# A one-core decoder layer: the first and last batches' instruction order written out call by call, and the routing done in three parts

## The edit

Steps 1 to 3 keep `step(t)`. What came before them and after them is now one written-out list of calls per engine, and the ring's order is written out with it. In these lists:

- At the start, ScalarE calls `logarithms(0, 0..2)` ahead of `head_lengths(1)`; the statistics of x and of the context are calls of their own, the context's in four pieces between other work.
- For the last batch, queries and latent keys are copied on ScalarE, maxima come in an early and a late half with a transpose each, and the scores alternate between the bank pairs `psS` and `psC`.
- Routing runs on parts of 12, 2 and 2 token tiles. Tiles 0 to 11 are compared with each other while the last batch's scores run; the parts that come later are compared with the earlier ones by `order_later`. Routing's scratch moves from E to the unit heads' stack, and its result is summed in the same PSUM bank, which leaves the ring for that.
- Expert 0's first two blocks follow among the last ranking matmuls, its other blocks after them; before, the first two were among the sixteen and the others behind.
- Many waits stay only for the batches that are named in them. The constant `1 + pi/2` is folded into the logarithm's scale.

```diff
-FIRST, LAST = -3, 11
+LAST = NB - 1
+PARTS = ((0, 12), (12, 14), (14, 16))
...
 # ScalarE
-            load_inv_std(slice(0, 2), 1)
+            act.wait_ge(x_var_ready, 1)
+            inv_std_of(slice(0, 2), x_rs_ready)
...
+            head_lengths(0)
+            x_inv_std()
+            logarithms(0, 0)
+            logarithms(0, 1)
+            logarithms(0, 2)
+            head_lengths(1)
+            logarithms(0, 3)
+            context_inv_std()
...
-            for t in range(FIRST, LAST):
+            for t in range(1, 4):
                 step(t)
...
+            last_queries(1)
+            last_queries(0)
+            last_keys(1)
+            last_keys(0)
+            inverse_sums(6, 1)
+            top_row(0, 0, "prA0")
+            value_tiles(7, 0)
+            top_row(0, 1, "prA1")
+            top_row(0, 2, "prA2")
+            value_tiles(7, 1)
+            last_scores_exp(0)
+            last_scores_exp(1)
...
 # VectorE: the ranking of all tiles before
-            for j in range(NT):
-                r = j % 4
-                if j >= 4:
-                    dve.wait_ge(g_used, j - 3)
-                pj = r16[:, 1, j:j + 1]
-                own = prow[:, j * P:(j + 1) * P]
-                dve.scalar_tensor_tensor(eqd[:, j % 2, :], own, pj, tri, ALU.is_equal, ALU.mult)
-                if j > 0:
-                    dve.tensor_scalar(G[:, r, 0:j * P], prow[:, 0:j * P], pj, None, ALU.is_lt)
-                if j < NT - 1:
-                    dve.tensor_scalar(G[:, r, (j + 1) * P:NT * P], prow[:, (j + 1) * P:NT * P], pj, None, ALU.is_le)
-                dve.drain()
-                dve.scalar_tensor_tensor(G[:, r, j * P:(j + 1) * P], own, pj, eqd[:, j % 2, :], ALU.is_lt, ALU.add)\
-                   .then_inc(g_ready, 1)
-            dve.wait_ge(rank_done, 1)
...
+            def order_later(i, tiles, first):
...
+                for k, j in enumerate(tiles):
+                    last = dve.tensor_scalar(G[:, i % 4, 2 * k * P:2 * (k + 1) * P], prow[:, first * P:(first + 2) * P],
+                                             pm[:, j:j + 1], None, ALU.is_le)
+                last.then_inc(g_ready, 1)
...
+            order_tile(10, 10, 12)
+            values_normed(7, 0)
+            top_probability(1)
+            order_tile(11, 11, 12)
+            top_expert(1)
+            values_normed(7, 1)
+            order_later(12, range(0, 8), 12)
+            second_residual(7)
+            order_later(13, range(8, 12), 12)
+            token_norm(7)
+            order_tile(14, 12, 14)
+            tokens_turned(7)
+            order_tile(15, 13, 14)
+            router_logits(7)
+            logit_shift(2)
+            top_probability(2)
+            top_expert(2)
+            order_later(16, range(0, 8), 14)
+            order_later(17, range(8, 14), 14)
+            order_tile(18, 14, 16)
+            order_tile(19, 15, 16)
+            destinations()
...
 # TensorE
+            def last_scores(u):
+                if u == 0:
+                    pe.wait_ge(v_stored, 2 * NB)
+                if u in (2, 6, 7):
+                    pe.wait_ge(exps_done, 8 * LAST + u - 1)
+                pair, half = 2 * (u // 4) + u % 2, u // 2 % 2
+                banks, highest = psC if u % 2 else psS, mT if u < 4 else mT2
...
+            def rank_later(i, tiles, first):
+                if i in (3, 4, 5, 6, 7, 16, 17, 18, 19):
+                    pe.wait_ge(g_ready, i + 1)
+                for k, j in enumerate(tiles):
+                    for t in range(2):
+                        mm = pe.matmul(psR[:, first + t, :], G[:, i % 4, (2 * k + t) * P:(2 * k + t + 1) * P], hotb[:, j, :],
+                                       start=False, stop=False, skip_group_check=True)
+                mm.then_inc(g_used, 1)
...
+            rank_tile(19, 15, 16)
+            hidden(2, 1)
+            hidden(2, 2)
+            hidden(2, 3)
+            outputs(0)
+            outputs(1)
+            hidden(3, 0)
+            hidden(3, 1)
+            hidden(3, 2)
+            hidden(3, 3)
+            outputs(2)
+            outputs(3)
```

More of the change, by code:

```diff
@@ L92 @@
 )
-def ring_uses():
-    uses, at = {}, 0
-    for t in range(FIRST, LAST):
[L99 to L106, removed]
+FILLS_AFTER = (
[23 rows of a table added]
+)
+def ring_uses():
+    uses, totals = {}, [0] * RING
+    steps = [(name, t + shift) for t in range(1, 4) for name, shift in FILLS_STEP if 0 <= t + shift < NB]
+    at, banks = 0, RING
+    for use in FILLS_BEFORE + tuple(steps) + FILLS_AFTER:
+        bank = at % banks
+        uses[use] = (bank, totals[bank])
+        totals[bank] += 1
+        at += 1
+        if use == ("mT", LAST):
+            at, banks = 0, 2
+    return uses, totals
+USES, RING_TOTALS = ring_uses()
 def wait(engine, sem, value):
@@ new lines, in _ @@
+            log_angle(3, 0)
+            scores_exp(2, 1)
+            kernel_value(3, 0)
+            scores_exp(2, 2)
+            log_angle(3, 2)
+            token_std(1)
+            scores_exp(2, 3)
+            kernel_value(3, 2)
+            scores_exp(2, 4)
+            scores_exp(2, 5)
+            inverse_sums(2, 0)
+            logarithms(4, 0)
+            logarithms(4, 3)
+            scores_exp(2, 6)
+            logarithms(4, 2)
+            scores_exp(2, 7)
+            latent_std(3)
@@ new lines, in _ @@
+            logarithms(4, 1)
+            head_lengths(6)
+            inverse_sums(2, 1)
+            angle_tables(4)
+            half_tangent(4, 3)
+            half_tangent(4, 0)
+            half_angle(4, 3)
+            half_angle(4, 0)
+            half_tangent(4, 2)
+            value_tiles(3, 0)
+            half_tangent(4, 1)
+            half_angle(4, 2)
+            half_angle(4, 1)
+            log_tables(4)
+            value_tiles(3, 1)
+            log_angle(4, 0)
+            kernel_value(4, 0)
@@ new lines, in _ @@
+            log_angle(4, 3)
+            token_std(2)
+            scores_exp(3, 0)
+            log_angle(4, 2)
+            scores_exp(3, 1)
+            kernel_value(4, 2)
+            scores_exp(3, 2)
+            log_angle(4, 1)
+            scores_exp(3, 3)
+            kernel_value(4, 1)
+            kernel_value(4, 3)
+            scores_exp(3, 4)
+            inverse_sums(3, 0)
+            scores_exp(3, 5)
+            logarithms(5, 2)
+            logarithms(5, 0)
+            scores_exp(3, 6)
@@ new lines, in _ @@
+            logarithms(5, 1)
+            scores_exp(3, 7)
+            logarithms(5, 3)
+            latent_std(4)
+            inverse_sums(3, 1)
+            angle_tables(5)
+            half_tangent(5, 1)
+            half_tangent(5, 0)
+            half_angle(5, 1)
+            half_tangent(5, 2)
+            half_tangent(5, 3)
+            half_angle(5, 2)
+            half_angle(5, 0)
+            half_angle(5, 3)
+            value_tiles(4, 0)
+            log_tables(5)
+            log_angle(5, 0)
@@ new lines, in _ @@
+            log_angle(5, 1)
+            log_angle(5, 2)
+            kernel_value(5, 0)
+            value_tiles(4, 1)
+            head_lengths(7)
+            kernel_value(5, 1)
+            scores_exp(4, 0)
+            kernel_value(5, 2)
+            scores_exp(4, 1)
+            log_angle(5, 3)
+            scores_exp(4, 2)
+            kernel_value(5, 3)
+            scores_exp(4, 3)
+            logarithms(6, 0)
+            scores_exp(4, 4)
+            logarithms(6, 2)
+            scores_exp(4, 5)
@@ new lines, in _ @@
+            token_std(3)
+            logarithms(6, 1)
+            scores_exp(4, 6)
+            inverse_sums(4, 0)
+            scores_exp(4, 7)
+            logarithms(6, 3)
+            latent_std(5)
+            inverse_sums(4, 1)
+            angle_tables(6)
+            half_tangent(6, 0)
+            half_tangent(6, 2)
+            half_tangent(6, 1)
+            half_angle(6, 2)
+            half_tangent(6, 3)
+            half_angle(6, 1)
+            half_angle(6, 3)
+            half_angle(6, 0)
@@ new lines, in _ @@
+            log_tables(6)
+            value_tiles(5, 0)
+            log_angle(6, 1)
+            log_angle(6, 2)
+            log_angle(6, 3)
+            value_tiles(5, 1)
+            kernel_value(6, 3)
+            kernel_value(6, 1)
+            log_angle(6, 0)
+            scores_exp(5, 0)
+            kernel_value(6, 2)
+            scores_exp(5, 1)
+            kernel_value(6, 0)
+            scores_exp(5, 2)
+            scores_exp(5, 3)
+            logarithms(7, 1)
+            scores_exp(5, 4)
@@ new lines, in _ @@
+            token_std(4)
+            logarithms(7, 2)
+            scores_exp(5, 5)
+            logarithms(7, 0)
+            scores_exp(5, 6)
+            inverse_sums(5, 0)
+            latent_std(6)
+            scores_exp(5, 7)
+            logarithms(7, 3)
+            inverse_sums(5, 1)
+            angle_tables(7)
+            half_tangent(7, 2)
+            half_tangent(7, 0)
+            half_angle(7, 2)
```

(326 more changed lines are left out.)

911 lines of the change are left out of this document (743 added, 168 removed), and 27 rows, old and new, of tables (FILLS_AFTER, FILLS_BEFORE).

## What the kernel has to compute

```python
x = x + attn(layernorm(x))        # 16 heads of 8; unit q, k; score = (1 + arccos(q.k)) ** -3.2,
                                  # divided by its row and column sums, then normalised
x = x + xattn(ctx, layernorm(x))  # queries from ctx (8 heads of 64); keys and values from x, with rotary
                                  # positions on the context's keys, softmax over 512 keys
tokens = layernorm(x).reshape(2048, 128)
probs = softmax(tokens @ router_w.T)            # 8 experts
order = lexsort((-top1_prob, top1_idx))         # rank of a token within its expert, by probability
final_e = where(pos_in_group < 320, top1_idx, 0)  # what does not fit goes to expert 0
x = x + sum over e of where(final_e == e, relu(tokens @ W1[e] + b1[e]) @ W2[e] + b2[e], 0)
```

## Where the time went without the edit

| | |
|---|---|
| time, median of 3 runs | 708.19 us |
| profiled execution, its own time | 709.23 us |
| its span | 707.4 us |
| PE busy | 561.7 us (79%) |
| DVE busy | 526.3 us (74%) |
| ACT (ScalarE) busy | 493.7 us (70%) |
| POOL (GpSimd) busy | 202.5 us (29%) |

### Its profile

The page is one execution under the profiler, slowest core; times in us unless marked ns, Lnnn a source line. Parts: engine busy times, 40 slices in busy tenths (PEclk is TensorE's granted clock), DMA queues, the critical chain, the costliest instruction groups (busy, mean ns, idle before and its releaser), DMA issues.

```text
span 707.4 us, 11961 instructions
## 1 busy us (share of the span) xinstructions
PE 561.7 (79%) x4646; PEld 329.3 (47%) x4646; DVE 526.3 (74%) x1128; ACT 493.7 (70%) x410; POOL 202.5 (29%) x169
## 2 busy tenths in 40 slices
PE   2425587699799889979979988997898857896994
PEld 0103143355255455544635544554454435664674
DVE  6796878978998998899898889767665238922441
ACT  1099778999999999999999999999811411112110
POOL 0074056008205603800740550280000000035144
PEclk9855557999999999999999999999998986968898
DMA  8600000000000000000000000000026000003500
GB/s 258 131 0 1 0 1 0 1 1 2 0 2 1 1 1 2 1 1 1 2 0 2 1 1 1 1 2 0 2 68 201 1 1 1 2 32 100 166 18 26
DMA packets 15529, 18.34 MB, mean 26 GB/s; under 512 B 1779, under 2 KB 11305, under 8 KB 15474
## 3 DMA queue, kind: packets, MB, share of 16 engines
q1 hardware_dynamic: 14034, 14.93, 7.4%
q0 software_dynamic: 1440, 2.65, 1.1%
HBM read 11.58 MB, written 6.60 MB: 26 GB/s over the span
## 4 chain that ended last, share of the span: by engine, by line
PE 32%; ACT 30%; DVE 23%; issue 5%; DVEq 4%; POOL 2%; PEld 1%; DMA 1%; SPq 0%; ACTq 0%; POOLq 0%; PEldq 0%
ACT L L455 5%; ACT L L461 5%; ACT L L471 5%; ACT L L477 4%; PE psS L1180 4%; ACT E L403 3%; PE psO L1191 3%; DVE X L677 3%; DVE ncol L705 3%; PE psW L1206 3%; DVE negm L794 2%; ACT X L443 2%; PE psW L1128 2%; PE psW L1046 2%; DVEq L692 2%
## 5 line engine op out<-in xcount | busy, mean ns | idle before, releaser
L352 POOL TENSOR_TENSOR L<-X,L 128x512 f32<-128x512 f32 x128 | 166.6, 1337 | 311.3 <-ACT X L443 311.3
L403 ACT ACTIVATE E<-psS 128x1024 f32<-128x1024 f32 x64 | 65.1, 1016 | 30.7 <-PE psS L1180 30.5
L794 DVE TENSOR_REDUCE negm<-psW 128x1 bf16<-128x512 f32 x128 | 81.6, 682 | 6.1 <-PE psW L1151 6.1
L677 DVE TENSOR_SCALAR X<-psC 128x1024 f32<-128x1024 f32 x64 | 77.8, 1216 | 9.1 <-PE psC L1067 7.1
L705 DVE TENSOR_REDUCE ncol<-L 128x8 f32<-128x2048 f32 x32 | 72.9, 2279 | 7.5 <-ACT L L477 7.4
L1180 PE MATMUL psS<-qf,kf 64*128 64x256 f32 x512 | 69.6, 392 | 0.0
L442 ACT ACTIVATE L<-X 128x2048 f32<-128x2048 f32 x32 | 60.8, 1900 | 5.6 <-PE psW L1078 5.4
L471 ACT ACTIVATE L<-L,cols 128x2048 f32<-128x2048 f32 x32 | 63.9, 1995 | 0.1
L1191 PE MATMUL psO<-E,V 128*32 128x256 f32 x1024 | 61.7, 381 | 0.0
L477 ACT ACTIVATE L<-L 128x2048 f32<-128x2048 f32 x32 | 61.0, 1908 | 0.6
L443 ACT ACTIVATE X<-X 128x2048 f32<-128x2048 f32 x32 | 60.6, 1895 | 0.0
(11 more groups left out here) (197 smaller groups left out, 1010.6 us busy)
## 6 DMA issues: line engine op xcount, KB each, us to landing
x_slots<-aoT SPq DMA_DIRECT2D x1, 2248.8 KB, 13.7
X<-in_w SPq DMA_DIRECT2D x1, 2048.0 KB, 9.8
L<-x_slots SPq DMA_DIRECT2D x7, 257.0 KB, 3.3
out_x<-L SPq DMA_DIRECT2D x4, 256.0 KB, 3.8
tok<-in_x SPq DMA_DIRECT2D x1, 896.0 KB, 6.1
kcs<-in_b SPq DMA_DIRECT2D x1, 512.0 KB, 3.3
L<-x_slots SPq DMA_DIRECT2D x7, 64.2 KB, 3.6
cst_s<-in_cst SPq DMA_DIRECT2D x1, 396.0 KB
```

Of the source, the lines that this page charges most:

```text
L352: last = pool.tensor_tensor(L[:, h, :, :], X[:, h, :, :], L[:, h, :, :], ALU.subtract)
L403: act.activation(E[:, u, :, :, :].rearrange("p h c q -> p h (c q)"), psS[:, :, :], ACT.Exp, scale=XD ** -0.5).then_inc(exps_done, 1)
L677: dve.tensor_scalar(X[:, 4 * g + 2 * pair:4 * g + 2 * pair + 2, :, :].rearrange("p a b c -> p (a b c)"), psC[:, :, :].rearrange("p a b -> ...
L794: dve.tensor_reduce(out=negm[:, k // 2 % 2, at:at + 1], in_=w, op=ALU.max, axis=AX, negate=True).then_inc(read, 1)
```

## A guess before measuring

Up to about 500 us ScalarE was taken to set the pace, after that a chain of waits. The sum was 708.2 - 32 + 5 - 7 - 4 = 670.2 us; predicted 670 us, range 656 to 684 us.

## On the chip

Run time went down by 2.7%.

The changed kernel takes 688.54 us (median of four runs, 687.65 to 689.44), against 708.2 us (706.66 to 708.83) for the kernel before, run beside it: a ratio of 0.9726, with a 95% interval of 0.9702 to 0.9749. The profiled execution took 687.72 us, its span is 685.9 us. The range of the forecast, 656 to 684 us, does not hold the time.

The account below looks back on a forecast made before the run.

Parts of the forecast that it names:

- 16 us in place of 48.4, or 32 less: First reduction over all logits to first scatter: probabilities and transpose 6 us, four ordering steps 7.5, destinations 2.5.
- 5 us lost net: Last batch: moved comparison tiles cost TensorE time, DVE's share falls in idle time, bank pairs return some waits; 5 us lost.
- 7 us gained at the start, kept because ScalarE is the limit afterwards: Start: of ScalarE's 24.7 us of square-sum waits, the 8.8 us one gets three pairs of logarithms ahead; 7 us gained.
- 4 us gained from the rewritten order of batches 4 to 7: Middle of the kernel, batches 4 to 7: the rewritten order of calls was to gain 4 us.
- strongest way to end slower: Batches 4 to 7: fixed order starves ScalarE by an eighth over some 320 us, 40 us lost, 716 us; slower 0.03.
- The scatter, the seven routed experts and the output stay: End of the kernel, behind the routing: scatter, seven routed experts and output were to stay, with no term in the sum.

## Review

### Why the prediction was right about the routing and 18.5 us too low

The main cause of the gain: routing was taken off the end. Once all logits were there, the kernel before took 48.4 us to the first scatter (580.66 to 629.07 us), in which DVE built sixteen comparison tiles 1.95 us apart; the changed kernel takes 13.8 us (585.36 to 599.12 us), 34.6 us less. With the new end alone (routing in parts, the last scores in two bank pairs and expert 0 behind the ranking), under the old start and old steps, the kernel took 693.33 us against 709.46; the routing without the rest of that end was not run. The main causes why no more than 19.7 us of it arrived: the rewritten order of steps 4 to 7 (the forecast's batches 4 to 7) costs 8.4 us, and expert 0's products, moved behind the ranking, hold up the routed experts by 9.0 us. With the old order put back for steps 4 to 7 the kernel took 680.15 us, with expert 0's second product left out 679.51, with both 671.34.

Point by point:

- **"16 us in place of 48.4, or 32 less", the tail of the routing: right in size.** Two tiles' probabilities, four ordering steps and the destinations took 3.2, 7.5 and 3.1 us by the trace, 13.8 in all, where the forecast had 6, 7.5 and 2.5 (its four steps of 1.95 us make 7.8, a slip without weight). But 8.9 of the 34.6 us less were expert 0's products, which stood between the last ranking matmuls of the kernel before; they were not saved, only moved, and the last point shows where to. No run moved them alone.
- **"5 us lost net" for the moved tiles: about right, but on another engine.** I took DVE's share to be free, since it was busy only 4.46 of 20 us there, and TensorE for the engine without room. It was DVE that came on the chain. From 553 to 574 us it works through comparison tiles, and the last batch's normed values, which stand behind them in its list, come late; TensorE waited 2.3 us for the first of them. From the end of the last score exponential to the last residual 12.5 us passed (565.44 to 577.94), 7.65 before (567.77 to 575.42). From that residual to the last logits it was 7.3 us, 5.1 before. The eight last exponentials, now in two bank pairs, were through in 18.1 us in place of 22.0. That is 4.9 + 2.2 - 3.9 = 3.2 us lost.
- **"7 us gained at the start, kept because ScalarE is the limit afterwards": too large, and for the wrong wait.** The forecast took the 8.8 us wait for square sums to be the one that the logarithms would fill. That one stayed, and the other, of 15.9 us, went, with 12.3 us of new waits for the cosines in its place. ScalarE then reached the tanh tables of batch 1 7.8 us earlier (100.74 against 108.57 us). With the new start alone the kernel took 706.79 against 709.46 us, a ratio of 0.9952 (0.9912 to 0.9992), which is 3.4 us; under the new end, the kernels with the new and the old start took 688.01 and 693.33 us, 5.3 apart. Where the rest of the 7 us goes was not settled.
- **"4 us gained from the rewritten order of batches 4 to 7": wrong, and the step that failed first.** It cost 8.4 us. ScalarE was busy 301.16 of the 320 us from 180 to 500, against 314.08 before, and 312.08 with the old order back. In that stretch it waited 16.6 us by the trace, against 3.3 before and 5.1 with the old order back: 6.3 for TensorE's scores, 4.3 for DVE's variances, 3.6 for GpSimd's differences, the rest small. So no single engine is late; which list makes them so was not tried. In my strongest way to end slower the order starved ScalarE by an eighth and cost 40 us; the mechanism is there, at about a fifth of that size. A first run with the old order back had stayed at 688.01 us, because at the seam between the old and the new lists DVE waited for router logits in front of the last batch's first residual; with that residual put ahead of them the 8 us showed. The waits that the change had dropped were back in both runs, so the 8 us came in spite of them.
- **"The scatter, the seven routed experts and the output stay": wrong.** Before, expert 0's first two blocks ran between the ranking matmuls, and the other two during the scatter. The change leaves seven of the sixteen first products and all the second ones behind the last ranking tile, 32.3 us of TensorE without a gap (596.6 to 628.9 us), while the scatter's first issue and the last one's landing lie only 21.7 us apart (599.1 to 620.8). DVE then sums all of expert 0's outputs before it copies expert 1's inputs, 4.4 us more. Together expert 1 started 13.6 us behind the load's issue, 4.6 before. The forecast put all this at nothing, as work beside the chain, though the chain of the kernel before ran through 8.9 us of it.

With what was measured in place of the forecast's terms the sum is 708.2 - 34.6 + 3.2 - 5.3 + 8.4 + 9.0 = 688.9 us, against 688.54. The terms come from different runs and traces, so that it comes so close is partly luck. It is luck, too, that the run with both losses removed, 671.34 us, lies beside the forecast's 670: there the order's 4 us never came and the start gave less than 7, while the tail gave 2.6 us more and the moved tiles took 1.8 less, and the run leaves 17.4 us of products out.

What the Trainium skill says on two of these points bears on reading them. "PSUM — Partial Sum Buffer", section "Engine vs sequencer instructions", has VectorE's queue as strict FIFO; the trace agrees: the copy of expert 1's inputs, ready at 629.3 us with its transposes, started at 633.9, behind sixteen sums that it does not need. "Perfetto Trace Analysis", section "Optimization Strategy", says that a kernel whose most-contended engine changes over time may gain from interleaving those regimes; here the ranking tiles under the scores agree with it (of the 34.6 us less behind the logits, all but the 8.9 of expert 0), and its price was paid on DVE (3.2 us net).

### What to carry to other kernels

When a serial tail is shortened, look at what was hidden behind it and list that work's own time: whatever ran beside the old tail or in its gaps is next on the chain, here 9.0 us of expert 0's products and sums. An order that has been worked out for many engines at once is to be checked stage by stage against the old one with milestones (one instruction per batch): a total that is 20 us better hid 8.4 us lost in one stage. And an engine that is mostly idle takes moved work for free only if nothing urgent stands behind it in its own list.

### What was not expected of the hardware

One duration was new. The logarithm of the angle takes a bias from a column in the kernel before, and each of its 32 passes over 128x2048 values took 1.99 us; with the constant folded into the scale, and a bias of 1.0, it took 1.90. That is 2.9 us of ScalarE's work that the forecast did not count; what it is worth in the kernel's time was not tried. What I had not expected is how little slack ScalarE's neighbours had: with ScalarE at 314.08 of 320 us, a reordering of calls of the same work, with TensorE at 280.68 and DVE at 280.41 of those 320 us, was enough to take some 11 us of ScalarE's work out of the stretch, beside the 2 that the shorter logarithm takes off there.
